# Row buffers, order of adds and pieces of a list in the expert layer of an attention and mixture kernel

### What is the reference?

```python
# x: (2, 1024, 256); S = 1024, D = 256, 16 heads, 8 experts, two of them for a token, d_ff = 1024
x = x + attn(rigid_transform(x, shift, angle), WQ, bQ, WK, bK, WV, bV, WO, bO)   # causal, per batch
u = zX * lap_x(x) + zY * lap_y(x) + zR * x * (1 - x)
logits = u @ W_router + b_router
top_vals, top_idx = top_k(logits, 2)
w = softmax(logits where chosen, else -inf)
for e in range(8):
    y = relu(u @ W1[e] + b1[e]) @ W2[e] + b2[e]
    out = out + y * w[:, e] * (e in top_idx)
return x + out
```

### What was edited?

Three things are changed. The row buffers y_tile are eight instead of three: tiles 0 to 7 have one each, tile 8 and all later ones go on by turns through the first three. The adds of the early tiles stand otherwise among batch 1's sixteen scatters: adds 0, 1 and 2 ahead of them, add 3 behind the first four, add 4 behind twelve, add 5 and on behind all; before, adds 0 and 1 stood ahead, add 2 behind eight and add 3 behind sixteen. The late list, made in one piece behind y_out of tile 3, is made in four pieces, behind y_out of tile 3, x_out of tile 6, y_out of tile 4 and x_out of tile 7; the last list stands behind y_out of tile 5 instead of behind tile 6's place of the first product.

```diff
--- before.py
+++ after.py
@@ -361,7 +361,7 @@
         x_tile = [tile([ROW]) for u in range(SLOTS)]
         x_t = tile([DC, P])
         tile = region(late_at + SB * H * (DH + 1))
-        y_tile = [tile([D]) for u in range(SLOTS)]
+        y_tile = [tile([D]) for u in range(EARLY_TILES - 1)]
         tile = region(SLOTS * (DC * FF + FC * D))
         hidden_t = [tile([FC, P]) for u in range(SLOTS)]
         b2_rows = region(B2_AT)([E, D])
@@ -554,7 +554,8 @@
                  ("first", 5, 0), ("x", 6, 0), ("second", 4, 0), ("h", 5, 0), ("first", 6, 0), ("x", 7, 0),
                  ("second", 5, 0), ("h", 6, 0), ("first", 7, 0), ("x", 8, 0), ("second", 6, 0), ("h", 7, 0),
                  ("first", 8, 0), ("second", 7, 0), ("h", 8, 0), ("second", 8, 0)]
-        LIST_BEHIND, LAST_BEHIND = ("second", 3), ("first", 6)
+        LIST_BEHIND = {("second", 3): 0, ("x", 6): 1, ("second", 4): 2, ("x", 7): 3}
+        LAST_BEHIND = "second", 5
         assert sum(k for _, _, k in EARLY) == len(LAST_PLAN)
         BEHIND, at_ = {}, 0
         for what_, t_, k_ in EARLY:
@@ -569,6 +570,10 @@
         for what_ in LAST_PLAN:
             USE_OF[what_] = FIRST_USE + len(USE_OF)
         USE_OF["turn_max", 0, 0] = CHUNKS
+
+        def y_place(t):
+
+            return t if t < EARLY_TILES - 1 else t % SLOTS
 
         def hidden_bank(t):
 
@@ -1042,7 +1047,7 @@
                 if t == FIRST_LAST:
                     pool_hold(copied, 16)
                 g_.indirect_dma_start(results if t < FIRST_LAST else out.rearrange("b s d -> (b s) d"),
-                                      bass.IndirectOffsetOnAxis(ap=home[:, t:t + 1], axis=0), y_tile[t % SLOTS],
+                                      bass.IndirectOffsetOnAxis(ap=home[:, t:t + 1], axis=0), y_tile[y_place(t)],
                                       None, compute_op=ALU.add).then_inc(y_stored, 16)
 
             for n in range(CUT_FIRST, CUT_END):
@@ -1057,13 +1062,14 @@
             for k in range(SB // 2):
                 sideways(1, k)
             pool.wait_ge(base_stored, 16)
-            for t in range(2):
+            for t in range(3):
                 add_tile(t)
-            for k in range(SB // 2):
-                scatter(1, range(SB + 2 * k, SB + 2 * k + 2))
-                if k % 2:
-                    add_tile(2 + k // 2)
-            for t in range(4, EARLY_TILES):
+            scatter(1, range(SB, SB + 2))
+            add_tile(3)
+            scatter(1, range(SB + 2, SB + 6))
+            add_tile(4)
+            scatter(1, range(SB + 6, 2 * SB))
+            for t in range(5, EARLY_TILES):
                 add_tile(t)
             pool.wait_ge(base_stored, 16 * NB)
             for t in range(EARLY_TILES, SLOT_TILES):
@@ -2037,24 +2043,28 @@
                 for k, (a, o) in enumerate(((0, 1), (1, 0), (0, 1))):
                     tt(sums[:, o, E // 2:], sums[:, a, E // 2:], sums[:, a, E // 2 - 2 ** k:E // 2 + E - 2 ** k], ALU.add)
 
-            def late_tiles():
-
-                ts(ex[:, 2], ex[:, 0], 1.0 / P, ALU.mult)
-                floor(FULL, ex[:, 2], ex_i[:], ex[:, 4])
-                tt(NEW, FULL, USED, ALU.subtract)
-                jump(LAST_JUMP)
-                steps.do(v.tensor_copy(LAST_AT, USED[:, 0:1]))
-                add_before()
-                ts(LAST_CUM, SUM, float(LAST_TILES), ALU.min)
-                tt(USED, USED, LAST_CUM, ALU.add)
-                tt(USED[:, 1:E], USED[:, 1:E], LAST_CUM[:, 0:E - 1], ALU.subtract)
-                ts(ex[:, 2], ex[:, 0], float(P - 1), ALU.add, 1.0 / P, ALU.mult)
-                floor(NEED, ex[:, 2], ex_i[:], ex[:, 4])
-                tt(NEW, NEED, USED, ALU.subtract)
-                jump(JUMP)
-                add_before()
-                listed(EARLY_TILES, FIRST_LAST - EARLY_TILES, SUM, JUMP, USED[:, 0:1])
-                dve.sem_inc(tiles_ready, 1)
+            def late_tiles(part):
+
+                if part == 0:
+                    ts(ex[:, 2], ex[:, 0], 1.0 / P, ALU.mult)
+                    floor(FULL, ex[:, 2], ex_i[:], ex[:, 4])
+                    tt(NEW, FULL, USED, ALU.subtract)
+                    jump(LAST_JUMP)
+                    steps.do(v.tensor_copy(LAST_AT, USED[:, 0:1]))
+                elif part == 1:
+                    add_before()
+                    ts(LAST_CUM, SUM, float(LAST_TILES), ALU.min)
+                    tt(USED, USED, LAST_CUM, ALU.add)
+                    tt(USED[:, 1:E], USED[:, 1:E], LAST_CUM[:, 0:E - 1], ALU.subtract)
+                    ts(ex[:, 2], ex[:, 0], float(P - 1), ALU.add, 1.0 / P, ALU.mult)
+                    floor(NEED, ex[:, 2], ex_i[:], ex[:, 4])
+                elif part == 2:
+                    tt(NEW, NEED, USED, ALU.subtract)
+                    jump(JUMP)
+                    add_before()
+                else:
+                    listed(EARLY_TILES, FIRST_LAST - EARLY_TILES, SUM, JUMP, USED[:, 0:1])
+                    dve.sem_inc(tiles_ready, 1)
 
             def last_tiles():
                 listed(FIRST_LAST, LAST_TILES, LAST_CUM, LAST_JUMP, LAST_AT)
@@ -2071,8 +2081,10 @@
 
             def y_out(t, u):
                 dve.wait_ge(y_made, t + 1)
-                if not isinstance(t, int) or t >= SLOTS:
+                if not isinstance(t, int) or t >= EARLY_TILES:
                     dve.wait_ge(y_stored, (t - (SLOTS - 1)) * 16)
+                elif t == EARLY_TILES - 1:
+                    dve.wait_ge(y_stored, (u + 1) * 16)
                 e = dve.value_load(tile_expert[0:1, bass.ds(t, 1)], min_val=0, max_val=E - 1)
                 v.tensor_tensor(y_tile[u], banks[5][:, 0:D], b2_rows[:, bass.ds(e, 1)].squeeze(1),
                                 ALU.add).then_inc(biased, 1)
@@ -2089,11 +2101,11 @@
                 if what == "x":
                     x_out(t, t % SLOTS)
                 elif what == "second":
-                    y_out(t, t % SLOTS)
+                    y_out(t, y_place(t))
                 for use in BEHIND[what, t]:
                     side(*use)
-                if (what, t) == LIST_BEHIND:
-                    late_tiles()
+                if (what, t) in LIST_BEHIND:
+                    late_tiles(LIST_BEHIND[what, t])
                 if (what, t) == LAST_BEHIND:
                     last_tiles()
```

### What does the profiler show before the change?

The page is one execution under the profiler, slowest core; times in us unless marked ns, Lnnn a source line. Parts: engine busy times, 40 slices in busy tenths (PEclk is TensorE's granted clock), DMA queues, the critical chain, the costliest instruction groups (busy, mean ns, idle before and its releaser), DMA issues.

```text
span 935.7 us, 14536 instructions
## 1 busy us (share of the span) xinstructions
PE 698.5 (75%) x4531; PEld 482.0 (52%) x4531; DVE 456.1 (49%) x1005; ACT 364.1 (39%) x920; POOL 330.6 (35%) x324
## 2 busy tenths in 40 slices
PE   0440222377688889888999988999869999999992
PEld 0330111143333333523335433788859999999992
DVE  6436565558467675586777873446311122111220
ACT  0122333274467745356474567302103222322220
POOL 1114454486888933211131116212521111111222
PEclk9876555596799999999999999899879999999997
DMA  6999788699843303999901004868869999999972
GB/s 210 308 287 317 269 296 287 231 306 343 258 169 119 109 19 127 302 301 295 373 2 47 1 2 137 286 220 255 270 215 295 330 331 319 281 351 379 359 215 22
DMA packets 136207, 216.15 MB, mean 231 GB/s; under 512 B 10357, under 2 KB 102058, under 8 KB 135978
## 3 DMA queue, kind: packets, MB, share of 16 engines
q1 hardware_dynamic: 114808, 150.78, 48.9%
q0 software_dynamic: 16784, 61.51, 21.1%
q10 hardware_dynamic: 4546, 3.08, 1.1%
HBM read 160.87 MB, written 56.37 MB: 232 GB/s over the span
## 4 chain that ended last, share of the span: by engine, by line
DMA 35%; PE 25%; DVE 17%; issue 10%; POOL 8%; ACT 3%; SPq 1%; POOLq 1%; DVEq 0%; ACTq 0%
DMA results<-arena,home 12%; DMA result<-arena,home 10%; DVE arena L1751 7%; PE psum L1460 6%; PE psum L1286 5%; PE psum L1474 3%; DMA arena<-table,tap_col 3%; DMA table<-arena 3%; POOL pairs_x L1034 3%; PE psum L1522 2%; DMA arena<-qk_rows 2%; POOL arena L891 2%; PE psum L1299 2%; PE psum L1420 2%; DMA qk_rows<-arena 1%
## 5 line engine op out<-in xcount | busy, mean ns | idle before, releaser
L1206 ACT ACTIVATE arena<-psum 128x512 f32<-128x512 f32 (+3 forms) x384 | 170.5, 491 | 129.2 <-PE psum L1474 93.9
L1751 DVE TENSOR_REDUCE arena<-psum 128x2 f32<-128x1024 f32 (+2 forms) x192 | 176.1, 955 | 64.0 <-PE psum L1292 49.9
L1256 ACT ACTIVATE arena<-psum,b_cols 128x128 f32<-128x128 f32 x312 | 84.9, 383 | 233.8 <-PE psum L1522 230.3
L1522 PE MATMUL psum<-arena 128*128 128x128 f32 x1248 | 152.5, 283 | 6.2 <-issue 3.6
L1522 PEld LDWEIGHTS psum<-arena 128*128 128x128 f32 x1248 | 151.3, 199 | 9.0 <-issue 7.4
L1531 PE MATMUL psum<-arena 128*128 128x256 f32 x624 | 144.1, 385 | 8.0 <-DVE arena L2081 8.0
L1531 PEld LDWEIGHTS psum<-arena 128*128 128x128 f32 x624 | 117.4, 193 | 24.0 <-issue 9.1
L1286 PE MATMUL psum<-arena 96*128 96x512 bf16 (+3 forms) x384 | 108.6, 350 | 26.3 <-DVE arena L1751 15.2
L1474 PE MATMUL psum<-arena 99*128 99x512 bf16 (+3 forms) x384 | 111.0, 335 | 14.6 <-ACT arena L1206 8.9
L2077 DVE TENSOR_TENSOR arena<-psum,arena 128x256 f32<-128x256 f32 x39 | 16.6, 425 | 155.5 <-PE psum L1531 72.6
L1460 PE MATMUL psum<-arena 128*32 128x512 f32 (+3 forms) x768 | 85.3, 517 | 4.0 <-POOL arena L1009 3.4
(11 more groups left out here) (213 smaller groups left out, 925.3 us busy)
## 6 DMA issues: line engine op xcount, KB each, us to landing
arena<-L_ffn_W SPq DMA_DIRECT2D x78, 1024.0 KB, 7.6
pairs_x<-zeros SPq DMA_DIRECT2D x4, 4160.0 KB, 25.4
arena<-qk_rows SPq DMA_DIRECT2D x16, 768.0 KB, 10.6
table<-arena SPq DMA_DIRECT2D x20, 384.0 KB, 9.9
qk_rows<-arena SPq DMA_DIRECT2D x16, 384.0 KB, 5.4
arena<-pairs_x SPq DMA_DIRECT2D x39, 130.0 KB, 6.4
qk_rows<-arena SPq DMA_DIRECT2D x16, 256.0 KB, 5.7
padded<-arena SPq DMA_DIRECT2D x2, 1328.0 KB
```

Of the source, the lines that this page charges most:

```text
L1206: nc.scalar.activation(probs[at % 2][h][:, q0:512], banks[turn % SCORE_BANKS][:, q0:512], ACT.Exp, scale=DH ** -0.5).then_inc(exp_done, 1)
L1256: ins = nc.scalar.activation(hidden_t[k % SLOTS][:, f], banks[hidden_bank(k) + f // 4][:, (f % 4) * P:(f % 4 + 1) * P], ACT.Relu, bias=b1_ ...
L1522: ins = t_.matmul(banks[first + f // 4][:, (f % 4) * P:(f % 4 + 1) * P], w1_slot[u][:, c, f * P:(f + 1) * P], x_t[:, c], start=c == 0, sto ...
L1751: return v.reduce_max(part[:, 2 * pair:2 * pair + 2, qb], psum[:, first:first + 2, 0:keys], AX_X)
```

### How long did it take before?

| what | value |
|---|---|
| timed runs, median (lowest, highest) | 944.18 us (934.48, 946.37) |
| profiled execution, span on its page | 935.7 us |
| PE busy | 698.5 us, 75% |
| DVE busy | 456.1 us, 49% |
| ACT busy | 364.1 us, 39% |
| POOL busy | 330.6 us, 35% |
| mean granted TensorE clock | 0.891 |
| chain that ended last | DMA 35%, PE 25%, DVE 17%, issue 10%, POOL 8% |
| of it: adds into results / into the output | 12.1% / 9.5% |

### Did it help?

The kernel now needs 1.1% less time.

The changed kernel takes 930.67 us (median of 19 runs, 923.59 to 936.75) against 941.21 us before (19 runs, 934.48 to 953.36): a ratio of 0.9888, 95% interval 0.9861 to 0.9914, so 10.5 us less. Ratios and intervals here go by the undisturbed (fast) executions alone, so a ratio can differ from the quotient of two medians, which are of all runs. The profiled execution took 930.67 us, with a span of 928.9 us.

A forecast was written before the change was run, and what follows sets the result against it. It took the end to follow the serial adds, with TensorE late between 640 and 714 us. The sum was 944.2 - 11 = 933 us, with 923 to 942 in 8 cases of 10.

The forecast's parts named there:

- the late part on the chain of adds: Behind tile 9's first product, the end follows the adds, each waiting until the one before has landed: 79.1 us in 14 waits.
- starts in the time scale of the kernel before: Add 4 at about 664 us, add 5 at 674, four more adds of about 7.5 us, add 9 at 702 to 705.
- the scatters end 2 us later: Batch 1's scatters, which tile 9 needs: one more add (1.6 us) between them makes them end about 2 us later.
- the danger that it named: Adds among the scatters hold back tile 9's rows by 10 us or more, early loads collide with adds; end about 950 us.
- tile 9's first product 11 to 13 us earlier: TensorE starts it at 684 to 687 us: split list gives about 3.4 and 2.7 us, eight buffers 5.6 and a slow product.
- VectorE's 29.4 us of waits for adds: Early tiles: with three row buffers VectorE waits for adds to land, 29.4 us in five pieces.
- move along unchanged: Behind add 9: the 30 later adds, the copy of the results included, keep the 9 to 12 us gained before them.

### Why was the prediction right, and where a step missed?

**The main cause.** The change puts adds 2, 3 and 4 earlier among batch 1's scatters, and that carries the gain: with only the adds dealt otherwise the kernel took 930.64 us against 939.32 (ratio 0.9866, 0.9805 to 0.9927, four runs); with the eight buffers and the split list but the adds as before it took 940.25 us (1.0022, 0.9982 to 1.0061). The adds of the tiles into the result are serial, each waiting until the one before it has landed, so all later ones follow from add 4.

Where the time came from is plain in GpSimd's timeline of the kernel before, where adds 2, 3, 5 and 8 start here:

```profile
657.32 1.61 POOL L1044 DMA_INDIRECT results<-arena,home  x1 [0.30 <-issue]
...
669.38 1.61 POOL L1044 DMA_INDIRECT results<-arena,home  x1 [0.30 <-issue]
...
687.61 1.55 POOL L1044 DMA_INDIRECT results<-arena,home  x1 [7.02 <-DMA results<-arena,home]
...
702.34 1.55 POOL L1044 DMA_INDIRECT results<-arena,home  x1 [3.59 <-DMA results<-arena,home]
```

Tile 2's rows were ready at 641 us and tile 3's at 649 (VectorE's timeline), but their adds stood behind eight and sixteen scatters in GpSimd's program and started at 657.32 and 669.38. After the change add 2 starts as soon as its rows are made, before the routing weights that the scatters need are there, and uses GpSimd time that was idle: its idle time ahead of the first scatter of batch 1 falls from 15.00 to 3.55 us. Add 4 then starts 49.4 us behind add 0 instead of 64.0.

From add 4 on there were two ways to the late adds in the kernel before, and the longer one led through TensorE. With three buffers, VectorE could write tile 7's rows only when add 4 had landed (686.85 us); TensorE's second product of tile 8 waited for that, tile 9's first product followed at 697.50, and add 9 at 714.03 us waited for tile 9's rows, not for add 8. VectorE's timeline of the kernel before has tile 7's rows and tile 9's:

```profile
687.67 0.42 DVE L2077 TENSOR_TENSOR arena<-psum,arena 128x256 f32<-128x256 f32 x1 [8.17 <-DMA results<-arena,home]
...
712.25 0.42 DVE L2077 TENSOR_TENSOR arena<-psum,arena 128x256 f32<-128x256 f32 x1 [3.79 <-PE psum L1531]
712.81 0.35 DVE L2081 TENSOR_SCALAR arena<-arena,weight 128x256 f32<-128x256 f32 x1
```

Earlier adds shorten both ways. With only the adds dealt otherwise VectorE's waits for buffers ahead of 700 us were gone, and tile 9's first product and add 9 each came 7.3 us earlier, add 9 still behind its rows. In the changed kernel tile 9's rows are there first, and add 9 waits for add 8 (7.08 us of idle time).

**The prediction, step by step.**
- It put the late part on the chain of adds, behind tile 9. By the two runs above the adds carry the gain. That add 9 waited for tile 9's rows before, and not for the adds, it did not say.
- It gave starts in the time scale of the kernel before. Moved into that scale (3.58 us off, the difference of the two adds 0), the changed kernel has add 4 at 664.4 us (forecast 664), add 5 at 673.7 (674), add 9 at 704.5 (702 to 705). Four adds between add 5 and add 9 took 7.7 us each (forecast 7.5).
- It let the scatters end 2 us later. The last one starts 55.1 us behind add 0 instead of 53.1. Of the danger that it named, tile 9's rows held back by 10 us did not come; the early loads do collide with the adds, and the 7.7 us for an add hold that price, as the forecast's 7.5 did.
- It put tile 9's first product 11 to 13 us earlier; it came 13.6 us earlier. It named the split list and the buffers for this, and with both, but the adds as before, it was 13.5 us earlier. But the earlier adds alone gave 7.3 us of it, as they free the three buffers in time; this the forecast left out. And TensorE's lead without the earlier adds is worth nothing measurable at the end.
- Two readings were off, without weight in the sum. It put VectorE's 29.4 us of waits for adds down to the early tiles, but only 14.1 us in two pieces lie ahead of 696 us; behind it, up to 830 us, the waits are much the same in both kernels, 15.3 us in three pieces before and 15.5 in four after. And 29 adds stand behind add 9, not 30.
- It let everything behind add 9 "move along unchanged". This step missed in the way, though hardly in the sum, and that the sum held there is luck. The distance from add 9 to the last add went from 212.1 to 211.2 us, but the path there is another one. The chain of the changed kernel leaves the adds at the copy of the results (start us, us, what):

```profile
799.30 3.71 DMA results<-arena,home
...
803.88 3.77 DMA results<-arena,home
...
809.02 8.52 DMA arena<-pairs_x
818.27 6.09 PE psum L1537 x16
824.37 3.57 PE psum L1528 x32
...
828.15 3.46 PE psum L1537 x16
...
907.63 3.47 PE psum L1537 x16
...
913.91 3.70 DMA result<-arena,home
```

TensorE runs ahead of the adds now. SyncE's program has the copy between the loads of tiles, and it waits there for add 22, 12.7 us instead of 8.4 before. The rows of a tile behind it come late, TensorE stands idle for 5.71 us, and its next product runs mostly at the lower of its two clock levels (granted clock 0.57 of full speed from 818.07 to 824.36 us, so mostly 1.2 GHz; 1.00, 2.4 GHz, in the same product before). TensorE's timeline, after and before:

```profile
817.59 0.69 PE L1516 MATMUL psum<-cst,arena 128*128 128x128 f32 x2 [5.71 <-DMA arena<-pairs_x]
818.07 6.29 PE L1537 MATMUL psum<-arena 128*128 128x256 f32 x16
```

```profile
824.16 0.44 PE L1510 MATMUL psum<-cst,arena 128*128 128x128 f32 x2 [0.66 <-DMA arena<-pairs_x]
824.44 3.62 PE L1531 MATMUL psum<-arena 128*128 128x256 f32 x16
```

So 5.05 us of idle time and 2.67 us of product are new, and TensorE's lead of 13.6 us at tile 9 is 7.3 us at its last product (294.6 us behind add 0 against 301.9). From the stall on the adds often wait for TensorE (23.5 us in five waits for VectorE's rows, 3.1 in one before).
- The size: 11 us were forecast from a first median of 944.18, and 10.5 were measured; over 19 runs the kernel before takes 941.21, 3.0 us less, and that covers the 2.3 us between the forecast 933 and the measured 930.67.

**What stays open.** Whether buffers and list add something on top of the adds. With the adds alone tile 9's first product came 6.3 us later than in the full change, add 9 2.2 us later (91.7 against 89.5 us behind add 0) and the last add 4.9 us later (305.6 against 300.7). That is one profile of each, and the one with the adds alone is of the slowest of its four runs (937.12 us); the timed runs (0.9805 to 0.9927 and 0.9861 to 0.9914) do not tell the two kernels apart. The earlier adds and the split list with three buffers were not run together, so no run shows that the changed kernel needs the eight buffers.

### What carries over to other kernels?

When a chain of dependent transfers sets the end, look for its members that are ready and stand behind other work in their engine's program: here two adds waited some 16 and 20 us behind scatters. Freeing the engine that feeds the chain (more buffers, less idle time) moved that engine by 13.5 us and the end by nothing measurable. Check a part's worth by running it alone: of three parts, one carried a clear gain. And look at what else that part moved: earlier adds also freed buffers, and TensorE came 7.3 us earlier without any new buffer.

### What did the runs show of the hardware?

An add lands much faster when the weight loads stand still. In the kernel before, adds 5 to 8 fell into TensorE's pause and followed each other 4.7 to 5.1 us apart; with TensorE early (eight buffers and split list, adds as before) the same adds were 8.9 to 10.2 us apart. The DMA share and rate of these stretches (us; busy time and count of PE, PEld, DVE, ACT, POOL; clock, DMA share, GB/s), in the kernel before:

```profile
687.61:702.34 14.73, 11.46 (x47) 10.01 (x48) 2.36 (x7) 0.00 (x0) 4.65 (x3) 0.65 0.44 99
```

and with buffers and list alone:

```profile
686.80:696.00 9.20, 6.54 (x42) 6.18 (x41) 2.02 (x8) 0.79 (x4) 1.55 (x1) 0.81 1.07 370
```

The last two columns are the DMA share (about 1 when all DMA engines are busy) and GB/s: at 99 GB/s an add was short, at 370 GB/s it was twice as long. The changed kernel has the same within one run: from add 5 to add 6 it took 4.69 us at 87 GB/s, from add 6 to add 7 9.10 us at 309. No run held the loads back and left the rest as it was, so that the loads are the cause is argued from these pairs. In the run with buffers and list the earlier TensorE brought its loads onto the adds, and what was won in front was lost in the chain: add 9 came 3.4 us later than before (102.4 against 99.0 us behind add 0).

The chain of the kernel before has the landing times themselves, adds 3 to 6 (start us, us from issue to landing):

```profile
669.38 8.48 DMA results<-arena,home
...
679.01 7.84 DMA results<-arena,home
...
687.61 3.93 DMA results<-arena,home
...
692.31 3.78 DMA results<-arena,home
```

The Trainium skill, DMA: Bandwidth & Descriptors, section "Anatomy of one DMA — SWDGE (gpsimd) path", has for a DMA from GpSimd a fixed part of about 2.0 us and, on top, the bytes divided by 436e3 (in us); for the 128 KB of an add that gives an estimate of 2.3 us. The quietest of these adds, the last one (35 GB/s while it ran), agrees with it if the time is counted behind its instruction: 3.78 us less the 1.55 us of the instruction itself leaves 2.23. The first two, beside loads at 285 and 382 GB/s, do not, at 8.48 and 7.84 us, and there the measurement decides.

The same page, section "Two DMAs through the same engine are not ordered", says that what a kernel author has for ordering a transfer behind another that touches the same bytes is the completion semaphore. The trace of the kernel before agrees so far that each add starts behind the landing of the one before it (add 4 landed at 686.85 us, add 5 started at 687.61); no run here tried adds without that wait.
